# Blocks of 128 rows, four at a time, in a mixture-of-experts layer, and 24 of its 64 sums placed inside the next attention

## The chip, the cores and the metric

The kernel runs on one NeuronCore of a Trainium2 chip, as one program. A core has a matrix engine (TensorE, PE in the rows), a vector engine (VectorE, DVE), a scalar engine (ScalarE, ACT), GpSimd (POOL), and SyncE (SP), which here only issues transfers. Each engine works through its own list of instructions in order and waits on semaphores; the order of a list is fixed when the program is built. The metric is the device time of one execution in microseconds. All arithmetic is in 32-bit floats.

## What is computed

Two decoder layers on 4 sequences of 1024 rows with 256 columns, each stage followed by a residual sum and a layer norm:

```python
x = ln(x + retention(x));  x = ln(x + cross_attention(x, ctx));  x = ln(x + ffn_64_experts(x))
x = ln(x + linear_attention(x)); x = ln(x + cross_attention(x, ctx)); x = ln(x + ffn_8_experts(x))

def ffn_64_experts(x):                   # the first feed-forward, which the change touches
    probs = softmax(x @ router_w + router_b)
    tw, ti = top_k(probs, 8); tw = tw / sum(tw)
    routed = sum over the row's 8 experts e of tw[e] * (silu(x @ w1[e] + b1[e]) @ w2[e] + b2[e])
    shared = sum over 2 experts of silu(x @ sw1 + sb1) @ sw2 + sb2
    return routed + shared
```

w1[e] is 256 x 64 and w2[e] is 64 x 256; the shared experts have 512 hidden columns each.

## The kernel before

Four phases follow each other: attention 0 (retention and cross-attention), feed (the 64 experts), attention 1, and gated (the 8 experts). Rows go through in 8 steps of 512 (128 rows of each sequence).

**Lists.** At the end of each step of attention 0, the "rank" job gives each of a row's 8 experts a place in the DRAM list `lists`, in pages of R0 = 256 rows that belong to one expert each. GpSimd writes every row to its 8 places (line 488 and, for the last step, 1426). Because every expert has a page open, 192 pages stand for 4096 x 8 rows: 128 full pages and 64 for the open ones. Blocks of the list are zeroed beforehand by 24 transfers of 2 MB (lines 396 to 397), which SP issues in the first rounds of attention 0 and a few in each later one.

**Feed.** `feed_order()` writes out one list of jobs that all engines follow. The jobs are:

- "pair" j, of 96: two pages (512 rows). SP loads them in two transfers of 256 KB (`load_pair`), three pairs ahead, PE turns them (line 1570, eight 128x128 pieces) into one bank per page, VectorE copies one page's bank to SBUF and ScalarE the other's (`turn_out`), PE multiplies by w1 (line 1582: 4 products of 256 rows by 64 columns, the two pages on two halves of the columns of the array), ScalarE applies silu, PE multiplies by w2 (line 1593: 4 products of 256 columns, the two pages on two halves of the rows of the array), ScalarE copies both banks out (`rows_out`) and SP stores them to `results` (line 1371). VectorE fetches each expert's w1 and w2 into small tiles (`stage`, lines 1489 to 1491), one pair ahead.
- "unit" n, of 65: a 1/8 of one step of the shared experts (PE lines 1605 and 1614). After 8 of them, "base" adds the result to the step's residual in `acc` on VectorE.
- "weigh": the gate values of one step are picked out (VectorE, 6 jobs per step).
- "sum" n, of 64 (8 per step): GpSimd gathers one expert result for each of 512 rows with 4 indirect transfers of 128 KB from `results` (`gather`, line 1294), 3 sums ahead, and VectorE adds them with their weights to `acc` (line 1308). The gather of a step's first sum waits until the stores of all pairs that may hold its rows are done: pairs 0 to 39 for step 0 and 8 more for each later step. After 8 sums follow the norm ("norm", VectorE) and a store of `acc` to `mid`.

The first 18 units come before pair 0. Pairs 0 to 39 have 6 units among them; from pair 42 on each pair has one sum, and most have one unit. The order holds a sum until its step's base is done. 53 of the 64 sums are in feed; the last 11 are "late" jobs in attention 1, three at its start and the others behind jobs named in `with_late` (its first three rounds). Attention 1 is a pipeline of rounds, of about 51 us each once it is full; each round works on one step of each stage. On GpSimd it has the two norm scalings ("ln1", "ln2", lines 449 to 452), an addition (line 479) and the writing of rows to the next lists (line 495).

## Time and profile before

| | us |
|---|---|
| median of 3 runs | 2417.74 |
| lowest and highest | 2409.01, 2421.12 |
| the profiled execution | 2405.62 |
| its span on the core | 2403.8 |
| attention 0, from the trace | 0 to about 756 |
| feed up to the first product by w1 | 756 to 880 |
| feed, from there to the first load of attention 1 | 880 to 1479 |
| attention 1 | 1479 to about 1962 |
| gated | 1962 to 2404 |

A row of the page or of an answer gives times in microseconds and durations of one instruction in nanoseconds. "L1582" is a line of the program. The part in brackets behind a row is how long the engine sat idle before it and what it was then released by. PEclk is the share of TensorE's full clock that was granted: 0.50 is 1.2 GHz and 1.00 is 2.4 GHz.

### The profile page before, as it was taken

Reading aid. Unit: us, or ns where it says so; the run is one execution under the profiler, and the core shown is the slowest. Engines: PE = TensorE matmul, PEld = TensorE weight load, DVE = VectorE, ACT = ScalarE, POOL = GpSimd, SP = SyncE. Lnnn points to the kernel's source line nnn. Section 1 sums busy time; section 2 is a strip of 40 time slices with the busy share of each in tenths; the row PEclk is TensorE's granted clock in tenths of the full one; section 3 lists DMA queues with packets and bytes.
Section 4 is the critical chain, followed back from the end, with each engine's and each line's share of the span. In section 5 each row is a group of like instructions: output and inputs, shape, how many; then the busy total and the mean of one; then the engine's idle time right before and its main releaser. Section 6 shows DMA issues by size and latency. Waiting matters only on the chain.

```text
span 2403.8 us, 48732 instructions
## 1 busy us (share of the span) xinstructions
PE 1890.7 (79%) x19529; PEld 1446.0 (60%) x19529; DVE 1189.5 (49%) x2878; ACT 615.9 (26%) x1019; POOL 770.9 (32%) x896
## 2 busy tenths in 40 slices
PE   4897876876752599977689895699988749999995
PEld 2674654654641266644356553477767639999995
DVE  3464543633532037645545444656655543565654
ACT  0231211211210135533323332144333311111110
POOL 0013335235327400045565445312232220123223
PEclk9997977877765699988789997788888769999998
DMA  9513423324325948866767666221110041223332
GB/s 337 195 50 117 144 90 126 126 69 158 126 95 193 254 136 276 281 205 205 252 223 250 198 206 223 101 98 37 46 56 35 28 138 55 71 87 97 100 91 75
DMA packets 241420, 339.60 MB, mean 141 GB/s; under 512 B 28475, under 2 KB 168495, under 8 KB 240431
## 3 DMA queue, kind: packets, MB, share of 16 engines
q1 hardware_dynamic: 208607, 245.74, 31.1%
q0 software_dynamic: 32592, 90.74, 11.9%
q8 instruction: 159, 2.61, 0.4%
q14 instruction: 62, 0.51, 0.1%
HBM read 161.41 MB, written 174.98 MB: 140 GB/s over the span
## 4 chain that ended last, share of the span: by engine, by line
PE 66%; issue 10%; another core or an unknown queue 7%; DVE 7%; ACT 4%; DMA 3%; POOL 1%; SPq 1%; DVEq 1%; POOLq 0%; ACTq 0%
PE d_gp L1942 5%; PE d_up L1942 5%; PE d_yp L1954 5%; PE e_sp_h L1605 4%; PE bank L1069 4%; PE e_sp_y L1614 4%; PE wide L1054 3%; PE e_yp L1593 3%; PE wide L1057 3%; PE e_hp L1582 3%; PE bank L1077 3%; PE e_xp L1570 2%; PE wide L1041 2%; PE bank L889 2%
## 5 line engine op out<-in xcount | busy, mean ns | idle before, releaser
L1294 POOL DMA_INDIRECT big<-results,slots x256 | 252.7, 987 | 437.4 <-DMA results<-e_y 314.4
L738 DVE RECIPROCAL rden<-bank 128x256 f32<-128x256 f32 x64 | 112.3, 1754 | 177.4 <-PE bank L1069 176.3
L488 POOL DMA_INDIRECT lists<-big,slots x160 | 154.6, 966 | 102.7 <-DVE slots L830 54.4
L449 POOL TENSOR_TENSOR rs<-mv,eps 128x4 f32<-128x4 f32 x32 | 6.4, 201 | 533.6 <-DVE mv L595 533.5
L546 ACT ACTIVATE pt<-wide 77x2048 f32<-77x2048 f32 x64 | 119.9, 1874 | 205.6 <-PE wide L1057 170.9
L1605 PE MATMUL e_sp_h<-e_sx,e_sw 128*128 128x512 f32 x256 | 138.3, 665 | 25.9 <-issue 21.3
L1439 DVE COPY e_xt<-e_xp 128x512 f32<-128x512 f32 x96 | 66.0, 687 | 174.4 <-remote 109.9
L1570 PE MATMUL e_xp<-e_ident,e_x 128*128 128x128 f32 x768 | 111.0, 285 | 46.5 <-issue 25.2
L1942 PEld LDWEIGHTS d_gp<-d_xt,d_ws 128*128 128x128 f32 x1136 | 139.5, 194 | 4.5 <-issue 1.0
L1593 PE MATMUL e_yp<-e_w2s,e_ht 64*128 64x256 f32 x768 | 125.9, 425 | 20.5 <-ACT e_y L1445 11.7
L1942 PE MATMUL d_gp<-d_xt,d_ws 128*128 128x128 f32 x1136 | 140.1, 277 | 0.6 <-issue 0.6
L1942 PE MATMUL d_up<-d_xt,d_ws 128*128 128x128 f32 x1136 | 139.4, 276 | 0.0
L1954 PE MATMUL d_yp<-d_wd,d_h 128*128 x568 | 134.2, 379 | 0.0
L1570 PEld LDWEIGHTS e_xp<-e_ident,e_x 128*128 128x128 f32 x768 | 89.9, 145 | 73.7 <-issue 53.6
L731 DVE TENSOR_REDUCE peak<-wide 128x16 f32<-128x1232 f32 x64 | 92.2, 1441 | 84.2 <-PE wide L1041 43.9
L1942 PEld LDWEIGHTS d_up<-d_xt,d_ws 128*128 128x128 f32 x1136 | 133.5, 193 | 0.0
L1445 ACT ACTIVATE e_y<-e_yp 128x512 f32<-128x512 f32 x192 | 105.4, 595 | 92.3 <-PE e_yp L1593 48.9
L1614 PEld LDWEIGHTS e_sp_y<-e_sw,e_sh 128*128 128x128 f32 x512 | 99.3, 195 | 49.1 <-issue 38.6
L1614 PE MATMUL e_sp_y<-e_sw,e_sh 128*128 128x256 f32 x512 | 125.1, 386 | 3.5 <-issue 3.3
L1582 PE MATMUL e_hp<-e_xt,e_w1s 128*64 128x256 f32 x768 | 111.2, 408 | 20.0 <-issue 10.9
L1842 ACT ACTIVATE d_gate<-d_gp 128x512 f32<-128x512 f32 x71 | 42.4, 597 | 324.7 <-PE d_gp L1942 324.7
L1057 PE MATMUL wide<-peak_t,sel 32*77 32x128 f32 x2048 | 119.6, 297 | 6.9 <-issue 6.8
(270 smaller groups left out, 3745.7 us busy)
## 6 DMA issues: line engine op xcount, KB each, us to landing
lists<-zero SPq DMA_DIRECT2D x24, 2048.0 KB, 15.7
e_x<-lists SPq DMA_DIRECT2D x192, 256.0 KB
results<-e_y SPq DMA_DIRECT2D x192, 256.0 KB
d_x<-lists SPq DMA_DIRECT2D x71, 128.0 KB
results<-d_y SPq DMA_DIRECT2D x71, 128.0 KB
e_w<-in_L_w SPq DMA_DIRECT2D x2, 4096.0 KB
x<-in_x SPq DMA_DIRECT2D x8, 512.0 KB, 5.5
xt<-in_x_t SPq DMA_DIRECT2D x32, 128.0 KB, 3.4
```

What stands on the lines that cost most here:

```text
L488: pool.indirect_dma_start(out=lists, out_offset=bass.IndirectOffsetOnAxis(ap=slots[:, b, i, k:k + 1], axis=0), in_=z2[i % 3][:, b, :], in_ ...
L546: empties(nc.scalar.activation(pt[0:CTX, p % 2].rearrange("k (j n) -> k j n", j=4), ps[0:CTX], ACT.Exp, scale=score_scale), job)
L738: step(nc.vector.reciprocal(rden[:, p % 2], ps[:, KC * P:]))
L1057: ins = mm(out[0:CTX, r, n * P:(n + 1) * P], sel[quarter(r), n], peak_t[quarter(r), toks(p)], start=False, stop=True, skip_group_check=True)
L1294: pool.indirect_dma_start(out=picked[:, c % NG, b, :], out_offset=None, in_=results[0:(PAGES_OF_STEP[s] + 1) // 2 * 2 * R0, :], in_offset= ...
L1570: ins = tr(xp[h][:, (t * KC + c) * P:(t * KC + c + 1) * P], x[:, j % NX, h, t, c * P:(c + 1) * P], ident[:])
L1582: ins = mm(hp[h * H0:(h + 1) * H0, 0:R0], w1s[:, j % NW, h, c], xt[:, j % 2, h, c], start=c == 0, stop=c == KC - 1)
L1593: ins = mm(yp[h][:, t * DM:(t + 1) * DM], ht[lanes, j % 2, t * P:(t + 1) * P], w2s[lanes, j % NW, 0:DM], start=True, stop=True)
L1605: ins = mm(sp_h[:], sw1[:, c, u * P:(u + 1) * P], sx[:, s % 2, c], start=c == 0, stop=c == KC - 1)
L1614: ins = mm(sp_y[b // 2][:, b % 2 * DM:(b % 2 + 1) * DM], sh[:, n % 2, b * P:(b + 1) * P], sw2[:, u], start=u == 0 and b % 2 == 0, stop=u = ...
L1942: ins = mm(out[T % 2][:, a * P:(a + 1) * P], ws[:, T % NW, n, c, a * P:(a + 1) * P], xt[:, T % 2, c], start=c == 0, stop=c == KC - 1)
L1954: ins = mm(yp[T % 2][:, 0:DM], h[:, T % 2, c * P:(c + 1) * P], wd_flat[:, bass.ds(e * (HC * DM) + c * DM, DM)], start=c == 0, stop=c == HC ...
```

## The change

Pages have 128 rows (R0 = P) and there are 320 of them, handled as 80 "quads" of four pages, again 512 rows each; `lists` and `results` shrink from 49152 to 40960 rows and the zeroing from 24 to 20 transfers of 2 MB. The SBUF layout of a quad puts 256 rows (two pages) in each half, 64 rows of either page in each 128x128 piece. So each product by w1 has 128 rows where it had 256, and each by w2 has 64 rows of output where it had 128: eight of each kind per quad, for four of each per pair. ScalarE alone copies the turned rows out, in one instruction of 1024 columns, and copies the results out in one instruction as well; silu is two instructions of 128 columns each. VectorE fetches four experts per quad. Loads and stores of a quad are one transfer of 512 KB each.

The shared experts' sums get a tile of their own (`base`), which SP sends to `mid` ("send"), and loads the next step's residual into once that has landed. `load_base` on GpSimd reads it back into `acc` behind the gather of each step's first sum, and `acc` has two tiles for three. The order is new as well: units 18 to 33 stand in quads 1 to 23, from quad 24 on every second quad has one unit, sums run from quad 26 on, 40 of them, and 24 are late: three at the start of attention 1, the others in its first five rounds. The load of the second half of the last phase's weights moves from round 4 to round 7 of attention 1.

```diff
-R0 = 2 * P
-PAIRS0 = (NT * K0 // R0 + E0) // 2
-ROWS0 = 2 * PAIRS0 * R0
+R0 = P
+QUADS0 = -(-(NT * K0 // R0 + E0 - 1) // 4)
+ROWS0 = 4 * QUADS0 * R0
+CLEAR = 16
...
-    behind = [("x0t", 0, 1), ("sig", 0, 0), ("tri", 0, 1), ("num", 0, 1), ("ct", 0, 0), ("wo", 0, 1), ("q", 0, 1),
-              ("mx", 0, 1), ("mx", 0, 3)]
+    behind = [("x0t", 0, 1), ("sig", 0, 0), ("tri", 0, 1), ("num", 0, 1), ("ct", 0, 0), ("wo", 0, 1)]
+    for i in range(4):
+        behind += [("q", i, 1), ("mx", i, 1), ("mx", i, 3), ("num", i + 1, 1)]
...
-                if not first and n == 4:
+                if not first and n == 7:
...
-LATE = STEPS * K0 - 11
+LATE = STEPS * K0 - 24
...
+    units(FIRST_UNITS)
+    for j in range(QUADS0):
+        order.append(("quad", j))
+        if to_send:
+            order.append(("send", to_send.pop()))
         if j < begun:
-            units(1 if j % 6 == 5 else 0)
+            if j:
+                weights(1)
+            units(0 if j % 3 == 0 else 1)
         else:
-            units(1)
+            weights(1)
+            units(1 if j % 2 else 0)
         if j >= begun + 2:
             sums(1)
...
-            pool.wait_ge(stored[s % NA], 16 * (s // NA))
-            pool.dma_start(acc[s % NA], by_step[s * P:(s + 1) * P]).then_inc(acc_in[s % NA], 16)
+            pool.wait_ge(base_sent, 16 * (s + 1))
+            if s >= NA:
+                pool.wait_ge(stored[s % NA], 16 * (s // NA))
+            pool.dma_start(acc[s % NA], out_by_step[s * P:(s + 1) * P]).then_inc(acc_in[s % NA], 16)
...
+            if k == 1:
+                load_base(pool, s)
...
+            def load_rows(s):
+                if s:
+                    sp.wait_ge(base_sent, 16 * s)
+                sp.dma_start(base, by_step[s * P:(s + 1) * P]).then_inc(base_in, 16)
+
+            def send_base(s):
+                sp.wait_ge(sy_used, s + 1)
+                sp.dma_start(out_by_step[s * P:(s + 1) * P], base).then_inc(base_sent, 16)
...
+            def turn_out(j):
+                act.wait_ge(x_full, j + 1)
+                move(xt[:, j % 2].rearrange("p h t c n -> p h (t c n)"), xp[:]).then_inc(xt_done, 1)
...
+                for a in range(2):
+                    rows = slice(a * H0, (a + 1) * H0)
+                    for c in range(KC):
+                        for h in range(2):
+                            ins = mm(hp[h * H0:(h + 1) * H0, a * R0:(a + 1) * R0].rearrange("p (t n) -> p t n", t=2),
+                                     w1s[:, j % NW1, h, a, c], xt[:, j % 2, h, :, c, rows], start=c == 0,
+                                     stop=c == KC - 1)
...
                 for t in range(2):
+                    for a in range(2):
+                        rows = slice(a * H0, (a + 1) * H0)
+                        for h in range(2):
+                            lanes = slice(h * H0, (h + 1) * H0)
+                            ins = mm(yp[rows, h, t * DM:(t + 1) * DM], ht[lanes, j % 2, a, t * H0:(t + 1) * H0],
+                                     w2s[lanes, j % NW2, a, 0:DM], start=True, stop=True)
```

The next two pieces are PE's list in the middle of feed, of the program before (one pair, then the start of the next) and of the changed one (one quad). e_xp is the bank that rows are turned into, e_hp takes the products by w1 and e_yp those by w2.

```order
L1570 MATMUL e_xp<-e_ident,e_x 128x128 [waits e_xt_done0,e_x_in1]
L1570 MATMUL e_xp<-e_ident,e_x 128x128 x3
L1570 MATMUL e_xp<-e_ident,e_x 128x128 [waits e_xt_done1]
L1570 MATMUL e_xp<-e_ident,e_x 128x128 x3
L1582 MATMUL e_hp<-e_xt,e_w1s 64x256 [waits e_xt_done1,e_h_done,e_xt_done0,e_staged]
L1582 MATMUL e_hp<-e_xt,e_w1s 64x256 x3
L1593 MATMUL e_yp<-e_w2s,e_ht 128x256 [waits e_y_done0,e_h_done]
L1593 MATMUL e_yp<-e_w2s,e_ht 128x256 [waits e_y_done1]
```

```order
L1597 MATMUL e_xp<-e_ident,e_x 128x128 [waits e_xt_done,e_x_in2]
L1597 MATMUL e_xp<-e_ident,e_x 128x128 x7
L1610 MATMUL e_hp<-e_xt,e_w1s 64x128 [waits e_h_done,e_xt_done,e_staged]
L1610 MATMUL e_hp<-e_xt,e_w1s 64x128 x7
L1624 MATMUL e_yp<-e_w2s,e_ht 64x256 [waits e_y_done,e_h_done]
L1624 MATMUL e_yp<-e_w2s,e_ht 64x256 x7
```

Products by w1 go from 4 of 256 rows to 8 of 128, those by w2 from 4 with 128 rows out to 8 with 64; the waits per half become one wait.

The next two pieces are SP's list between the first shared rows and the first pair or quad, before and now (e_sx are rows for the shared experts, mid<-big is "send", big<-res a residual, e_x the rows of a pair or quad):

```order
L1374 DMA big<-res 128x4x256 [waits scattered1_0,scattered0_0]
L1366 DMA e_x<-lists 128x512 [waits e_put]
L1366 DMA e_x<-lists 128x512 x5
L1358 DMA e_sx<-res_t 128x2x128 [waits e_sh_full]
L1358 DMA e_sx<-res_t 128x2x128 x3
```

```order
L1375 DMA e_sx<-res_t 128x2x128 [waits e_sh_full]
L1375 DMA e_sx<-res_t 128x2x128 x3
L1394 DMA mid<-big 128x4x256 [waits e_sy_used]
L1390 DMA big<-res 128x4x256 [waits e_base_sent]
L1381 DMA e_x<-lists 128x2x512 [waits e_put,scattered1_0,scattered0_0]
```

What moved is that the load of the first quads now stands behind two sends and the wait for their landing.

On GpSimd, one full round of attention 1, before and after (rs is the norm scaling, x1b the addition, lists<-x_1 the writing of rows, big<-results a gather of a late sum):

```order
L449 TENSOR_TENSOR rs<-mv,eps 128x4 [waits mv2_done_1]
L450 TENSOR_TENSOR rs<-mv,minus 128x4 [waits pool_step]
L451 TENSOR_TENSOR rs<-rs,half 128x4
L452 TENSOR_TENSOR rs<-rs 128x4 [waits pool_step]
L495 DMA lists<-x_1,slots 49152x256 [waits slot_done_1]
L495 DMA lists<-x_1,slots 49152x256 x7
L449 TENSOR_TENSOR rs<-mv,eps 128x4 [waits mv1_done_1]
```

```order
L497 DMA lists<-x_1,slots 40960x256 [waits slot_done_1]
L497 DMA lists<-x_1,slots 40960x256 x7
L1312 DMA big<-results,slots 128x256 [waits e_summed]
L1312 DMA big<-results,slots 128x256 x3
L1312 DMA big<-results,slots 128x256 [waits e_summed]
L1312 DMA big<-results,slots 128x256 x3
L1290 DMA mid<-big 128x4x256 [waits e_out_done]
L1312 DMA big<-results,slots 128x256 [waits e_summed]
L1312 DMA big<-results,slots 128x256 x3
L451 TENSOR_TENSOR rs<-mv,eps 128x4 [waits mv1_done_1]
```

Up to four gathers per round now stand between the writing of rows and the next norm scaling, in rounds 2 to 5.

## Rows read from the trace of the kernel before

**Rows 1.** The page, its first line.
```profile
span 2403.8 us, 48732 instructions
```

**Rows 2.** Stretches: length, busy time per engine, clock, DMA share, GB/s.
```profile
core 0: us, PE busy (x) PEld busy (x) DVE busy (x) ACT busy (x) POOL busy (x), PEclk, DMA share, GB/s
880.00:1040.00 160.00, 151.38 (x1064) 98.43 (x1062) 111.94 (x247) 89.69 (x169) 0.00 (x0) 1.00 0.82 280
1040.00:1476.00 436.00, 352.85 (x1783) 218.41 (x1783) 208.57 (x571) 142.37 (x260) 237.04 (x246) 0.88 0.66 213
...
1132.00:1152.00 20.00, 7.60 (x25) 4.20 (x26) 4.35 (x12) 3.20 (x6) 12.85 (x14) 0.50 0.45 138
1160.00:1180.00 20.00, 14.03 (x108) 8.80 (x104) 13.64 (x43) 10.19 (x20) 7.15 (x8) 1.00 0.93 303
```

**Rows 3.** Timeline of PE: a pair and a unit at the full clock.
```profile
1340.04 1.04 PE L1570 MATMUL e_xp<-e_ident,e_x 128*128 128x128 f32 x8
1341.00 1.08 PE L1582 MATMUL e_hp<-e_xt,e_w1s 128*64 128x256 f32 x8
1342.02 1.13 PE L1593 MATMUL e_yp<-e_w2s,e_ht 64*128 64x256 f32 x8
1343.08 1.98 PE L1605 MATMUL e_sp_h<-e_sx,e_sw 128*128 128x512 f32 x4
1344.90 1.89 PE L1614 MATMUL e_sp_y<-e_sw,e_sh 128*128 128x256 f32 x8
1346.63 1.04 PE L1570 MATMUL e_xp<-e_ident,e_x 128*128 128x128 f32 x8
```

**Rows 4.** Timeline of SP: stores of pairs 42, 50, ... 90; attention 1's first load.
```profile
1050.93 0.32 SPq L1371 DMA_DIRECT2D results<-e_y  x1
1110.85 0.81 SPq L1371 DMA_DIRECT2D results<-e_y  x2
1171.12 0.81 SPq L1371 DMA_DIRECT2D results<-e_y  x2
1229.28 0.81 SPq L1371 DMA_DIRECT2D results<-e_y  x2
1289.44 0.81 SPq L1371 DMA_DIRECT2D results<-e_y  x2
1357.58 0.81 SPq L1371 DMA_DIRECT2D results<-e_y  x2
1423.97 0.81 SPq L1371 DMA_DIRECT2D results<-e_y  x2
...
1479.10 0.37 SPq L372 DMA_DIRECT2D x<-mid  x1
```

**Rows 5.** Groups of instructions, 1040 to 1476: gathers on POOL, sums on DVE.
```profile
L1294 POOL DMA_INDIRECT big<-results,slots x224 | 221.2, 988 | 416.6 <-DMA results<-e_y 314.4 <-issue 71.5 <-DVE big L1308 30.6
L1308 DVE SCALAR_TENSOR_TENSOR big<-big,weights 128x256 f32<-128x256 f32 x212 | 88.6, 480 | 23.5 <-DMA big<-results,slots 16.7 <-issue 5.6
```

**Rows 6.** The chain that ended last, start of the pairs (start, length, what).
```profile
880.27 1.01 PE e_hp L1582 x8
...
886.94 4.07 DMA e_x<-lists
```

**Rows 7.** Timeline of PE in attention 1: small products side by side.
```profile
1608.89 0.70 PE L1009 MATMUL bank<-v,sigk 128*64 128x65 f32 x8
...
1618.42 1.08 PE L1069 MATMUL bank<-pt,vals 77*32 77x128 f32 x32
1619.31 1.06 PE L1069 MATMUL bank<-pt,ones 77*32 77x128 f32 x32
```

**Rows 8.** Timeline of DVE in one round of attention 1.
```profile
1652.46 0.19 DVE L749 COPY lg<-bank 128x32 f32<-128x32 f32 x1 [4.32 <-PE bank L1085]
...
1670.36 0.69 DVE L589 TENSOR_TENSOR x<-bank,x 128x512 f32<-128x512 f32 x1 [4.58 <-PE bank L1023]
```

**Rows 9.** Timeline of POOL in the same round.
```profile
1649.99 0.96 POOL L495 DMA_INDIRECT lists<-x,slots  x1 [0.30 <-issue]
1673.86 0.20 POOL L449 TENSOR_TENSOR rs<-mv,eps 128x4 f32<-128x4 f32 x1 [22.90 <-DVE mv L595]
```

More of the change, by code:

```diff
@@ L328, in blanks @@
         def blanks(i):
-            most = [(NB * P * K0 * (n + 1) // R0 + E - 1) // 8 + 1 for n in range(STEPS)]
+            most = [(NB * P * K0 * (n + 1) // R0 + E - 1) // CLEAR + 1 for n in range(STEPS)]
             return range(most[i - 1] if i else 0, most[i])
@@ L1144, in sums @@
         for _ in range(n):
-            if eighth[0] < STEPS * K0 and ("base", eighth[0] // K0) in order:
+            if eighth[0] < STEPS * K0:
                 order.append(("sum", eighth[0]))
@@ L1149, in sums, with weights @@
                 eighth[0] += 1
-    units(18)
-    for j in range(PAIRS0):
-        order.append(("pair", j))
-        if 0 < j <= 6 * STEPS:
-            order.append(("weigh", j - 1))
+    def weights(n):
+        for _ in range(n):
+            if weigh[0] < 6 * STEPS:
+                order.append(("weigh", weigh[0]))
+                weigh[0] += 1
+    units(FIRST_UNITS)
+    for j in range(QUADS0):
+        order.append(("quad", j))
+        if to_send:
+            order.append(("send", to_send.pop()))
         if j < begun:
-            units(1 if j % 6 == 5 else 0)
-        else:
-            units(1)
+            if j:
+                weights(1)
+            units(0 if j % 3 == 0 else 1)
+        else:
+            weights(1)
+            units(1 if j % 2 else 0)
         if j >= begun + 2:
@@ L1164, in feed_order @@
         sums(1)
+    if to_send:
+        order.append(("send", to_send.pop()))
     sums(STEPS * K0)
-    return [job for job in order if job[0] not in ("sum", "norm") or job < (job[0], LATE // K0 if job[0] == "norm" else LATE)]
+    return [job for job in order if job[0] not in ("sum", "norm") or job < (job[0], (LATE - 5) // K0 if job[0] == "norm" else LATE)]
 def feed_phase(nc, sems, shared_sems, d, w1, w_in, lists, page_ends, results, slots, weights, last_x2, last_slots, src, src_t, dst,
@@ L1300, in add_up @@
             s, k = n // K0, n % K0
[L1301 removed]
+            if k == 0:
+                dve.wait_ge(acc_in[s % NA], 16 * (s // NA + 1))
             if n:
@@ L1349, in late_on_vector @@
                 norm(dve, STEPS - 1)
-            if n == STEPS * K0 - K0 + 4:
-                norm(dve, STEPS - 2)
+            if n < STEPS * K0 and n % K0 == 4:
+                norm(dve, n // K0 - 1)
         @block.sync
@@ L1529, in _ @@
                     pair = slice(n % 6 // 3 * 2, n % 6 // 3 * 2 + 2)
-                    place, cw = (routed[:, s % 2, a].rearrange("p (b e) -> p b e", b=NB)[:, pair] for a in range(2))
+                    place, cw = (routed[:, a].rearrange("p (b e) -> p b e", b=NB)[:, pair] for a in range(2))
                     if n:
@@ L1631, in _ @@
                         shared_out(n - 1)
-                if kind == "pair":
+                if kind == "quad":
                     if n == 0:
```

247 lines of the change are left out of this document (116 added, 131 removed).

## The prediction

> **What bounds the kernel now.** I read the stretches first, then timelines. The span is 2403.8 us [rows 1], and 1.8 us more lie around it in the profiled execution (2405.6), whose sum I make; the median is 12.1 us above it. Only feed and attention 1 change their order, so these two count.
>
> Feed's pairs have two parts. Up to the first sum PE is nearly always busy, at the full clock, while DMA moves 280 GB/s [rows 2]. A pair costs PE 3.04 us (1340.04 to 1343.08) and a unit 3.55 us (1343.08 to 1346.63) [rows 3]. From 880.27 [rows 6] to the store of pair 42 at 1050.93 [rows 4] PE has 43.5 pairs and 9 units, 132 + 32 = 164 us, and the trace says 170.7: PE sets this part, with 6.5 us of waits.
>
> Once sums run, that is over. The stores of pairs 42, 50, 58, 66, 74, 82 and 90 are 59.9, 60.3, 58.2, 60.2, 68.1 and 66.4 us apart [rows 4]. PE's work in these steps of eight pairs differs widely: pairs 50 to 57 have no unit (24.3 us), the last three steps have eight (8 x 3.04 + 8 x 3.55 = 52.7 us). Even without units a step takes 60 us, so something other than PE sets a floor. In it lie the gathers: busy and issue time of (221.2 + 71.5) / 56 sums = 5.23 us per sum, 41.8 us per step, and GpSimd waits for result stores too [rows 5]. And while gathers come in a burst, everything slows: from 1132 to 1152 DMA moves 138 GB/s and PE is busy 7.6 of 20 us, at 1.2 GHz, after it had idled; with few gathers, DMA reaches 303 GB/s [rows 2]. So eight sums cost about 60 us of feed whatever PE has to do beside them. That is the number that matters most here.
>
> **The change, part by part.** *Fewer blocks.* Before, 96 pairs of 512 rows; now 80 quads of 512. Sixteen times a pair's work goes. What it is worth depends on where it falls: before sums begin, 3.04 us each; in steps with sums, perhaps nothing by itself.
>
> *A quad on PE.* The turning is as before. Products by w1 are 8 of 128 rows for 4 of 256: equal columns streamed, twice the weight loads. Products by w2 stream 256 columns each, 8 for 4, and equal time needs four of them abreast, on quarters of the array; the trace has none of that form. Bounds: 0 if four run abreast, 1.06 us per quad (a second 1342.02 to 1343.08 [rows 3]) if two do. The nearest rows are 32 records with four column groups: 0.89 us (1618.42 to 1619.31), 28 ns each, where a unit's 256-column records, one after the other, take 1.73 / 8 = 216 ns, so 108 for 128 columns [rows 7, 3]. Four do run abreast there, and I take 0. For w1, eight records with 64 weight columns on all rows take 0.70 us at half the clock [rows 7], hence at most 0.70 us for sixteen at the full one; doubling the loads costs nothing I can see. The trace shows two records for each product.
>
> The Trainium skill says against this (TensorE: Matmul & The Clock Gate, Packing small matmuls) that a weight load overlaps a running product only where the row groups differ, which w1's do not. By that rule the eight added loads would lie open; the row with 64 columns on all 128 rows speaks against it, and the time it would give is that of rival 2. On w2 the skill (TensorEngine Tiling, Tiling Modes) has four independent 64 x 64 tiles that load and multiply in parallel, which agrees with my choice; no row here shows that form.
>
> *Copies.* ScalarE takes over VectorE's half. It was busy 89.7 us in 160 for 41 pairs, 2.2 us per pair; VectorE 111.9, 2.7 [rows 2]. With the other half ScalarE comes to 2.8 to 2.9, below the 3.04 of PE; VectorE loses one copy and gains four small ones, about even. The cover is PE's pair time; a quad with unit has more of it. Price 0, bounds 0 and 0.3 us per quad.
>
> *Start.* The first quad's load now stands behind the second "send" and its landing, which waits for base 1. Two landings of about 4.07 us [rows 6] follow each other, and before, the path from base to the first product covered some 2 of these 8. I take +6, bounds 0 and 10; PE waits for it with nothing queued but quads.
>
> *Up to the store of quad 26.* 27.5 quads and 17 units (18 to 34): 83.6 + 60.4 + the same 6.5 = 150.5 us, for 170.7.
>
> *Steps with sums.* Forty sums in feed for 53, so five steps for six. PE has 8 x 3.04 + 4 x 3.55 = 38.5 us in each, between the 24.3 and the 52.7 that gave 60.3 and 60.2; I take 60, 300 us in all, for 373.0. Each step has extra on GpSimd and SP: the residual read back behind the first gather, and SP waits for a send to land (4.07 us) with the next load and store behind it; three quads are loaded ahead, which covers it. Gathers alone give the lower bound of 41.8 plus waiting, the 68.1 of the dearest step the upper.
>
> *The end.* Before, from the store of pair 90 to attention 1's first load 55.1 us [rows 4], in which PE has 4.5 pairs and 5 units, 31.4 us; 23.7 are waits, with one step's first gathers in them. Now 12.5 quads and 9.5 units, 38.0 + 33.7 = 71.7; three gathers and no sum come in here, so I take half the waits, 12, and 3.5 because the last store stands behind the last send: 87.2.
>
> Feed from the first product: 6 + 150.5 + 300 + 87.2 = 543.7, for 1479.10 - 880.27 = 598.8 [rows 4, 6]. Gain 55.1.
>
> *Zeroing and the prologue.* 8 MB less in all and one residual load less before the first quad; PE was not waiting for the former. Gain 2, bounds 0 and 8.
>
> *Attention 1.* Thirteen more sums, 4 x 0.48 = 1.9 us of VectorE each [rows 5], plus one more step's statistics and two norms, about 30 us. In the first two rounds GpSimd's gathers already stand before the first norm scaling; there is one more (5.23), a store that waits for VectorE's norm, and a load: +9, bounds 5 and 20. In rounds 2 to 5 four sums stand per round. VectorE sits idle 4.32 and 4.58 us behind the second and the fourth of the four places [rows 8], so three of the four find cover; the one behind the counting of pages does not wholly: 1.5 us x 4 = +6, bounds 0 and 30. GpSimd is idle 22.90 us between writing rows and the next scaling [rows 9], enough for three gathers (15.7). If that cover is gone, scaling comes late and ScalarE, then PE, wait.
>
> Sum: -55.1 - 2 + 15 = -42; 2405.6 - 42 = 2363.6 in a profiled execution, 2376 as a median.
>
> **Rivals.**
> 1. *The floor follows the work.* The 60 us could be half PE: slow stretches at 1.2 GHz, and PE's work is what catches up. For it: the last two steps, 68.1 and 66.4, have much work. Against: 24.3 and 52.7 us of work both gave 60. With steps of 50, -50: 2326.
> 2. *Small products are not abreast.* +1.06 us per quad where PE sets the time, 27.5 + 12.5 = 40 quads: +42, the steps still under their floor at 47 us of work: 2418. The skill's rule on weight loads would end here too.
> 3. *Steps get longer.* One sum per quad and quads that come closer put more DMA beside each gather, and the sum now waits for the residual's landing as well; VectorE waits, and the fetch of experts behind it. At 68 us per step, +40: 2416.
> 4. *The other side: late gathers before the norms.* In attention 1 GpSimd runs its list in order. If the gathers end after the scaling is ready, each of the thirteen added ones lies on the path. It decides where a round's gathers exceed the 22.90 us; they need 15.7 at the least, and a sum late on VectorE uses the rest. 13 x 5.23 = 68 for the 6 counted: +62, 2438.
> That it doesn't do what it says is excluded for the block count, which is fixed in the program; in rivals 2 and 3 its worth is gone.
>
> **How the numbers follow.** Forecast 0.52 (its own range 2350 to 2405: steps of 55 to 65, attention -9 to +4 around its 15), rival 1 0.16, rival 2 0.12, rival 3 0.12, rival 4 0.08. About 0.5% (12 us) is what a measurement of this kernel can tell from no change. Faster by more, below 2405.7: forecast, rival 1 and a third of a quarter, 0.04, of rivals 2 and 3, 0.72. Within: the rest of these two, 0.19 after 0.01 is moved out at the top. Slower, above 2429.8: rival 4 and that 0.01, 0.09. The range for 8 in 10 reaches from rival 1 to the top of rivals 2 and 3, 2322 to 2425; rival 4 and the outer part of rival 1 are outside.
>
> **What would show it.** First product by w1 near 886; quads 3.04 us apart where no unit stands; w2's sixteen records in about 1.06 us (2.1 means rival 2). The store of quad 26 150 us later, then five steps of 60 us by the stores of quads 34 to 66 (50 is rival 1, 68 rival 3). Attention 1's first load near 1422. GpSimd's wait before a round's first scaling still above 0; at 0 it is rival 4. What would make all this wrong: a floor that was not the gathers' but the pairs' own transfers, which fewer and larger ones would lower, or units that fill PE's gaps in the first 24 quads less well than they add up.

## The result and the profile after

The changed kernel takes 2429.42 us (median of 11 runs, 2423.74 to 2440.55), the kernel before 2411.17 beside it (11 runs): ratio 1.008, 95% interval 1.0057 to 1.0104. It is 0.8% slower, where 2376 and "faster" had been forecast. The profiled execution took 2433.02 us; its first line answers [rows 1].

```profile
span 2431.2 us, 50552 instructions
```

First SyncE's timeline, which answers [rows 4]: the stores of quads 1, 26, 34, 42, 50, 58, 66 and 80, the last "send", attention 1's first load and the first load of gated.

```profile
896.35 0.36 SPq L1385 DMA_DIRECT2D results<-e_y  x1
1034.50 0.36 SPq L1385 DMA_DIRECT2D results<-e_y  x1
1104.52 0.36 SPq L1385 DMA_DIRECT2D results<-e_y  x1
1176.54 0.36 SPq L1385 DMA_DIRECT2D results<-e_y  x1
1239.84 0.36 SPq L1385 DMA_DIRECT2D results<-e_y  x1
1317.38 0.36 SPq L1385 DMA_DIRECT2D results<-e_y  x1
1375.31 0.36 SPq L1385 DMA_DIRECT2D results<-e_y  x1
...
1460.26 0.36 SPq L1394 DMA_DIRECT2D mid<-big  x1
1460.66 0.51 SPq L1385 DMA_DIRECT2D results<-e_y  x1
1464.92 0.36 SPq L374 DMA_DIRECT2D x<-mid  x1
...
1985.54 0.34 SPq L1798 DMA_DIRECT2D d_ident<-in_ident  x1
```

The steps of eight quads are 70.0, 72.0, 63.3, 77.5 and 57.9 us apart, 340.8 in all, 68.2 on average. Counting the stores again turned up a slip in the prediction: the rows in [rows 4] that it calls pairs 50, 58, ... 90 are stores 49, 57, ... 89 (two transfers each), so its first step holds seven pairs. By right numbers the six steps from store 42 to 90 take 379.6 us, 63.3 each.

| stretch | before | forecast | after |
|---|---|---|---|
| first product by w1, start and prologue | 880.3 | 884.3 | 889.4 |
| from it to the store of quad 26 | | 150.5 | 145.1 |
| five steps with sums | | 300 | 340.8 |
| from there to attention 1's first load | | 87.2 | 89.6 |
| attention 1's first load at | 1479.1 | 1422 | 1464.9 |
| attention 1 | 482.7 | 497.7 | 520.6 |
| gated, to the end of the span | 442.0 | 442.0 | 445.6 |

(Gated begins at 1961.84 before.) Feed ends 14.2 us earlier for 57.1 forecast with the prologue, attention 1 takes 37.9 us more for 15, gated 3.6 more for 0: +27.4 in the profiled pair, +18.3 in the medians. Against the forecast, the loss has two places: the steps with sums and attention 1.

How far one profile can be trusted for a stretch: e1 below has the changed kernel's order up to quad 65, and its five steps take 331.8 us for 340.8; e10 and e12 share their order too, with 354.1 and 367.8. So a difference of 9 to 14 us in the steps of two profiles shows nothing by itself.

**A quad on TensorE** is as forecast. Its timeline, for [rows 3]:

```profile
893.12 1.10 PE L1610 MATMUL e_hp<-e_xt,e_w1s 128*64 128x128 f32 x16
894.14 1.09 PE L1624 MATMUL e_yp<-e_w2s,e_ht 64*64 64x256 f32 x16
895.16 1.98 PE L1635 MATMUL e_sp_h<-e_sx,e_sw 128*128 128x512 f32 x4
896.99 1.89 PE L1644 MATMUL e_sp_y<-e_sw,e_sh 128*128 128x256 f32 x8
898.71 1.04 PE L1597 MATMUL e_xp<-e_ident,e_x 128*128 128x128 f32 x8
```

Sixteen records of either kind take 1.1 us, as eight did, so rival 2 is out. The four products by w2 do run abreast, which is what the Trainium skill (TensorEngine Tiling, Tiling Modes) has of its 64 x 64 tiles. The rule of the Trainium skill against w1's added weight loads (TensorE: Matmul & The Clock Gate, Packing small matmuls) does not show: 1.10 us for the 1.08 of before.

**Steps with sums.** The stretches of the changed kernel, with and without a row of gathers, and the five steps as a whole (for [rows 2]):

```profile
core 0: us, PE busy (x) PEld busy (x) DVE busy (x) ACT busy (x) POOL busy (x), PEclk, DMA share, GB/s
1038.00:1072.00 34.00, 11.97 (x74) 7.63 (x73) 12.74 (x39) 3.53 (x7) 22.80 (x24) 0.68 0.49 153
1072.00:1105.00 33.00, 30.57 (x260) 20.33 (x260) 21.72 (x65) 17.98 (x28) 11.10 (x11) 0.92 0.72 236
...
1034.50:1375.30 340.80, 249.54 (x1856) 158.06 (x1856) 176.70 (x577) 117.20 (x180) 182.02 (x183) 0.80 0.66 214
```

While GpSimd issues 24 gathers from 1038 to 1067, the other engines all but stop: TensorE runs 74 records in 34 us, then 260 in the next 33. The groups of 1040 to 1465 (for [rows 5]) give GpSimd 169.9 + 90.6 = 260.5 us of busy and issue time for 166 transfers, 6.3 us per sum where it was 5.23, and have VectorE wait 15.8 us for the residual:

```profile
L1312 POOL DMA_INDIRECT big<-results,slots x166 | 169.9, 1023 | 110.7 <-issue 90.6 <-DVE big L1327 19.7 <-DMA results<-e_y 0.3
L1327 DVE SCALAR_TENSOR_TENSOR big<-big,weights 128x256 f32<-128x256 f32 x160 | 66.9, 479 | 28.3 <-DMA big<-mid 15.8 <-DMA big<-results,slots 9.2 <-issue 3.0
```

How the stop looks from inside, on TensorE:

```profile
1046.23 1.69 PE L1624 MATMUL e_yp<-e_w2s,e_ht 64*64 64x256 f32 x16
1047.86 1.97 PE L1597 MATMUL e_xp<-e_ident,e_x 128*128 128x128 f32 x8
1053.27 1.02 PE L1610 MATMUL e_hp<-e_xt,e_w1s 128*64 128x128 f32 x8 [3.45 <-issue]
...
1056.72 0.37 PE L1610 MATMUL e_hp<-e_xt,e_w1s 128*64 128x128 f32 x1 [0.93 <-issue]
1058.14 0.37 PE L1610 MATMUL e_hp<-e_xt,e_w1s 128*64 128x128 f32 x1 [1.05 <-issue]
1059.54 0.37 PE L1610 MATMUL e_hp<-e_xt,e_w1s 128*64 128x128 f32 x1 [1.03 <-issue]
1061.64 0.37 PE L1610 MATMUL e_hp<-e_xt,e_w1s 128*64 128x128 f32 x1 [1.73 <-issue]
1063.74 0.59 PE L1610 MATMUL e_hp<-e_xt,e_w1s 128*64 128x128 f32 x2 [1.73 <-issue]
1072.03 1.98 PE L1624 MATMUL e_yp<-e_w2s,e_ht 64*64 64x256 f32 x16 [7.70 <-ACT e_y L1465]
```

on ScalarE:

```profile
1070.86 1.02 ACT L1465 ACTIVATE e_y<-e_yp 128x1024 f32<-128x1024 f32 x1 [17.74 <-remote]
```

and on VectorE:

```profile
1070.91 1.02 DVE L1519 COPY e_w2s<-e_w 64x257 f32 x4 [12.51 <-remote]
```

Products that wait for nothing in the profile start one by one, 1.4 or 2.1 us apart. Both other engines wait for the same thing, the product of L1624 that began at 1046.23 and is recorded as done at 1047.9, and both go on at 1070.9. The trace's semaphore events, which no view prints, put its release 22.9 us behind its recorded end; in the 24 quads before the first gather such a release comes 0.04 us behind it. Fifteen releases of w2's products come over 1 us late in feed, 117 us in all.

**Attention 1.** The first result row block is stored 139.4 us after the first load, before 115.4; the next three stores add 10.7, the rest 3.2. Rows for [rows 9], of GpSimd in the first round:

```profile
1505.94 0.82 POOL L1290 DMA_DIRECT2D mid<-big  x1 [18.24 <-DVE big L1348]
1517.38 0.81 POOL L1296 DMA_DIRECT2D big<-mid  x1
1533.63 0.21 POOL L451 TENSOR_TENSOR rs<-mv,eps 128x4 f32<-128x4 f32 x1
```

and of VectorE there:

```profile
1520.67 0.15 DVE L597 BATCH_NORM_AGGREGATE mv<-stats 128x2 f32<-128x6 f32 x1
1522.25 1.70 DVE L1327 SCALAR_TENSOR_TENSOR big<-big,weights 128x256 f32<-128x256 f32 x4 [1.43 <-DMA big<-mid]
```

The statistics are ready at 1520.8; GpSimd, held 18.24 us by the store of step 4 and then busy with gathers, scales at 1533.63 without a wait of its own. That is rival 4's picture, in round 0 instead of rounds 2 to 5. (In the kernel before, too, GpSimd scales in round 0 without a wait of its own, but 55.1 us after the first load instead of 68.7.) In the next four rounds GpSimd still waits 4.72, 10.20, 2.28 and 6.91 us before its first scaling, for 12.14, 30.00, 22.90 and 22.66 before.

### The profile page after: what moved, and what is told of

The parts are those of the page before. It is cut to its first block, busy times and chain, and to the rows that moved or that the text cites. A ratio compares the mean times of both kernels' runs of the same rounds, so it can differ in the third digit from the quotient of the medians.

```text
span 2431.2 us, 50552 instructions
## 1 busy us (share of the span) xinstructions
PE 1868.7 (77%) x20427; PEld 1444.5 (59%) x20427; DVE 1166.2 (48%) x3042; ACT 623.0 (26%) x955; POOL 780.3 (32%) x899
## 4 chain that ended last, share of the span: by engine, by line
PE 64%; another core or an unknown queue 9%; issue 9%; DVE 8%; ACT 3%; DMA 3%; POOL 1%; SPq 1%; DVEq 1%; POOLq 0%; ACTq 0%
PE d_gp L1972 5%; PE d_up L1972 5%; PE d_yp L1984 5%; PE e_sp_h L1635 5%; PE bank L1071 4%; PE e_sp_y L1644 4%; PE wide L1056 3%; PE e_yp L1624 3%; PE e_hp L1610 3%; PE wide L1059 3%; PE e_xp L1597 3%; PE bank L1079 2%; PE bank L891 2%; PE wide L1043 2%
## 5 line engine op out<-in xcount | busy, mean ns | idle before, releaser
L1312 POOL DMA_INDIRECT big<-results,slots x256 | 258.6, 1010 | 367.8 <-DMA results<-e_y 215.8
L1610 PE MATMUL e_hp<-e_xt,e_w1s 128*64 128x128 f32 x1280 | 110.3, 302 | 49.0 <-issue 28.6
L1624 PE MATMUL e_yp<-e_w2s,e_ht 64*64 64x256 f32 x1280 | 111.6, 428 | 25.4 <-issue 14.6
L1610 PEld LDWEIGHTS e_hp<-e_xt,e_w1s 128*64 128x64 f32 x1280 | 80.2, 148 | 76.5 <-issue 54.6
L1841 POOL DMA_INDIRECT d_picked<-results,slots x64 | 63.5, 992 | 184.2 <-DMA results<-d_y 171.6
L1327 DVE SCALAR_TENSOR_TENSOR big<-big,weights 128x256 f32<-128x256 f32 x256 | 106.9, 479 | 32.0 <-DMA big<-mid 17.2
L1597 PE MATMUL e_xp<-e_ident,e_x 128*128 128x128 f32 x640 | 95.8, 292 | 31.8 <-issue 16.2
```

What stands on the lines that cost most here:

```text
L1312: pool.indirect_dma_start(out=picked[:, c % NG, b, :], out_offset=None, in_=results[0:-(-PAGES_OF_STEP[s] // 4) * 4 * R0, :], in_offset=ba ...
L1597: ins = tr(xp[:, h, (t * KC + c) * P:(t * KC + c + 1) * P], x[:, j % NX, h, t, c * P:(c + 1) * P], ident[:])
L1610: ins = mm(hp[h * H0:(h + 1) * H0, a * R0:(a + 1) * R0].rearrange("p (t n) -> p t n", t=2), w1s[:, j % NW1, h, a, c], xt[:, j % 2, h, :, c ...
L1624: ins = mm(yp[rows, h, t * DM:(t + 1) * DM], ht[lanes, j % 2, a, t * H0:(t + 1) * H0], w2s[lanes, j % NW2, a, 0:DM], start=True, stop=True)
```

## The experiments

All ratios are to the kernel before, run beside it on the same chip, with 95% intervals. "Front" is from the first store to that of quad 26, "steps" the five steps of eight quads after it (quads 27 to 66, wherever the sums stand), "tail" from there to attention 1's first load, all from one profile each (us).

| kernel | ratio | front | steps | tail | attention 1 |
|---|---|---|---|---|---|
| changed | 1.0080 | 138.1 | 340.8 | 89.6 | 520.6 |
| e1 11 late sums | 1.0112 (1.0078 to 1.0146) | 138.0 | 331.8 | 138.0 | 485.2 |
| e3 sums from 34 | 0.9969 (0.9939 to 0.9998) | 137.8 | 307.3 | 95.8 | 517.3 |
| e4 residual early | 1.0122 (1.0054 to 1.0190) | 137.8 | 350.3 | 87.6 | 516.6 |
| e5 one at a time | 0.9921 (0.9893 to 0.9949) | 136.3 | 291.4 | 116.0 | 528.0 |
| e6 units back | 0.9913 (0.9882 to 0.9944) | 136.8 | 356.3 | 52.0 | 524.0 |
| e7 e6 and sums from 34 | 0.9986 (0.9959 to 1.0013) | 128.3 | 336.2 | 80.3 | 527.9 |
| e8 no gathers | 0.9593 (0.9533 to 0.9653) | 136.2 | 231.9 | 88.5 | 526.9 |
| e9 table early | 1.0091 (1.0056 to 1.0125) | 136.4 | 340.1 | 91.1 | 531.6 |
| e10 e6 and e9 | 0.9863 (0.9822 to 0.9903) | 121.1 | 354.1 | 53.8 | 525.9 |
| e11 e10, two at a time | 0.9856 (0.9814 to 0.9899) | 120.0 | 357.7 | 52.4 | 523.4 |
| e12 e10, 16 late | 0.9900 (0.9859 to 0.9940) | 119.6 | 367.8 | 75.1 | 508.1 |
| e14 half the gathers | 0.9772 (0.9743 to 0.9802) | 136.2 | 266.2 | 92.6 | 531.7 |
| e15 e10, sums from 29 | 0.9767 (0.9743 to 0.9791) | 120.0 | 321.7 | 52.8 | 525.4 |
| e16 plain loads | 0.9708 (0.9682 to 0.9734) | 137.3 | 245.0 | 88.9 | 524.8 |
| e17 sums from 29 | 0.9976 (0.9952 to 1.0000) | 138.0 | 316.7 | 91.5 | 521.5 |
| e18 e10, sums from 30 | 0.9843 (0.9796 to 0.9889) | 109.3 | 334.1 | 68.8 | 515.7 |

### What in the gathers costs time: e8, e14, e16

```diff
+            for b in range(NB if issued(c) else 0):       # e8; e14: NB // 2 of the NB
...
+                if NG <= c < LATE:                         # e16
+                    pool.dma_start(picked[:, c % NG, b, :], results[b * P:(b + 1) * P, :]).then_inc(got[c % NG], 16)
```

> The changed kernel without the transfers of gathers 4 to 39: GpSimd keeps its waits and VectorE its sums (of stale rows), so 144 of 160 gathers' transfers in feed are left out and with them part of the result. Theory A (the gathers' rows slow the other engines): steps of eight quads fall from 68 us to near TensorE's 38.5, at most 45, feed ends 115 to 150 us earlier: 2280 to 2315. Theory C (the sums on VectorE, their place in its list or SyncE's sends set the step): steps stay above 55 us.

> The changed kernel with two of the four transfers of gathers 4 to 39 (half the rows of a sum are stale, so the result is not the reference's). None costs 43.5 us a step, all cost 68. If the cost goes with the number, a step takes 54 to 58 us and the time is 0.98 to 0.99 of before. If the releases come late only in long rows, which two transfers per sum (2.6 us of GpSimd's time per quad) no longer make, the steps are 44 to 48 us, 0.96 to 0.97 of before.

> The changed kernel with gathers 4 to 39 fetched by plain transfers of the same size (128 rows of 1 KB each, always the first rows of the results, so the result is not the reference's), issued by GpSimd at the same places with the same waits. If the bytes and the place in GpSimd's list make the steps long, they stay at 62 to 68 us and the time within 1% of the changed kernel's (1.008 of before). If it is the indirect kind of transfer, the steps fall to the 41 to 47 us of the kernel without gathers, no release of TensorE comes more than 1 us late, and the time goes to 0.96 to 0.97 of before.

The five steps without gathers (e8), to set beside the row 1034.50:1375.30 above, whose columns they have:

```profile
1048.60:1280.50 231.90, 206.40 (x1859) 140.87 (x1857) 175.79 (x580) 118.85 (x180) 35.79 (x40) 0.94 0.71 235
```

and with plain loads (e16):

```profile
1041.40:1286.40 245.00, 207.42 (x1856) 142.54 (x1856) 174.65 (x579) 118.97 (x180) 113.76 (x183) 0.92 0.87 298
```

The same TensorE records take 231.9 us without gathers (46.4 a step, 43.3 behind the first; theory A), 245.0 with plain loads of the same bytes, 340.8 with gathers. Plain loads move 298 GB/s in place of 214 and cost 13 us; so all but 13 of the 108.9 us lie neither in the bytes nor in the sums nor in SyncE's list. Late releases of w2's products fall from 15 (117 us) to 3 (18 us) in e8 and 4 (20 us) in e16, and all of these lie beside the gathers that the two kernels keep: in e16 at 1039.1, 1053.8, 1280.8 and 1288.8 us, with its gathers at 1037.4 to 1059.4 and 1277.2 to 1293.0. Beside plain loads none is over 1 us late. Of the 108.9 us between e8 and the changed kernel, 43.1 are busy time (249.54 less 206.40 for the same records, at a granted clock of 0.80 for 0.94) and the rest is idle. Plain loads and gathers take the same kind of queue with the same load: in these five steps q0, software_dynamic, moves 26.68 MB in 9278 packets in e16 and 26.75 MB in 9312 in the changed kernel. Two things go with the kind. GpSimd issues four plain loads in 2.1 to 2.4 us, four gathers in 5.0; and the plain loads read the same first 512 rows of `results` each time, the gathers rows from all over it. So e16 alone parts the indirect kind neither from GpSimd's longer work on it nor from the scattered addresses. Half the gathers cost 0.0179 of the 0.0487 that all cost (0.9772, 1.0080 less 0.9593), 37%. That points to a cost that grows faster than the number, but the intervals (0.0067 either way on the first difference) do not exclude a half. Its steps, 71.5 us for the first and 45.2 to 51.3 for the others, fit neither of its two theories whole.

### The size of the products: e2

```diff
+                for a in range(2):
+                    rows = slice(a * P, (a + 1) * P)
...
+                        for a in range(2):
+                            at = t * P + a * H0
+                            ins = mm(yp[h][a * H0:(a + 1) * H0, t * DM:(t + 1) * DM], ht[lanes, j % 2, at:at + H0],
```

> The kernel before with each product by w1 cut into two of 128 rows and each by w2 into two of 64 rows out, so that TensorE has the quad's 24 products for the pair's 16 and nothing else changes. Theory A: while GpSimd issues gathers one behind the other, every engine starts only about one instruction in 0.7 us or slower (in the changed kernel from 1054 to 1066 us TensorE's records of L1610 stand 0.7, 1.4 or 2.1 us apart with no wait), so what counts in that time is the number of instructions: the steps of eight pairs with sums get longer, from 63 to about 68 us, +20 to +40 in all, and the part without sums stays at 3.04 us per pair. Theory B: the steps are set by the gathers and the wait for the stores alone, and the smaller products cost nothing anywhere: the time stays within 5 us of before. A third case, products by w2 not abreast, would show in the part without sums, 1.06 us per pair.

Measured: ratio 1.0109 (1.0079 to 1.0140), +26 us. Stores 1 to 42 take 172.6 us for 165.9, the six steps 400.4 for 379.6, the tail 51.7 for 48.5. The six steps of the kernel before:

```profile
1051.00:1430.60 379.60, 302.37 (x1545) 188.01 (x1544) 185.29 (x512) 123.54 (x226) 201.67 (x210) 0.87 0.67 215
```

and of e2:

```profile
1057.50:1457.90 400.40, 328.35 (x2305) 206.99 (x2305) 187.92 (x514) 123.43 (x225) 198.31 (x208) 0.85 0.64 204
```

Finer products of the same columns cost 0.16 us a pair in the part without sums and 3.5 us a step (66.7 for 63.3) among the gathers, as theory A has it. That brings pairs to the steps of the changed kernel (68.2) and of e1 (66.4). The total is clear of noise, the split is not: one of the six, 84.1 us for 57.3, holds more than the whole 20.8, and the other five together take 316.4 us for 322.4.

### The halves of the change: e1, e12

```diff
-    for i in range(4):
-        behind += [("q", i, 1), ("mx", i, 1), ("mx", i, 3), ("num", i + 1, 1)]
-LATE = STEPS * K0 - 24
+LATE = STEPS * K0 - 11
```

> The changed kernel with 11 late sums as before (53 in feed) instead of 24. It separates the two halves of the change. In the changed kernel attention 1 takes 38 us longer than before (520.6 for 482.7) and feed ends only 14 us earlier. If the 24 late sums are the cause of the 38 us, attention 1 goes back to about 483 to 488 here, and feed gets the 13 sums back: these then stand on quads that had none, at the price of a step (68 us for 8 sums less the 38 us of PE work that is there anyway, so about +49). Sum about 2440. If attention 1 is longer for another reason (the blocks of the list, the base tile), it stays near 520 and the time goes to about 2475. If sums on the last 13 quads are nearly free, the time falls below 2411, and the late sums were the whole fault.

> As the one with units and table load, with 16 late sums for 24. Eight sums leave attention 1, where thirteen were worth 35.4 us (485.2 for 520.6), so attention 1 is 13 to 25 us shorter, near 500; feed gets eight gather groups more, at 2.95 to 3.06 us each (e1: 38.4 us for 13; without gathers: 110 us for 36): 24 us longer. So within 0.4% of the one with 24 either way. If the first two rounds of attention 1 hold most of the cost (22 of the 38 us arose there), they stay: 516, and the time is 15 us above.

With 11 late sums attention 1 is back at 485.2, feed's end moves from 1464.9 to 1503.4: 35.4 us against 38.4, or 2.7 and 3.0 us per sum. (The tail is 48.4 us longer, the steps, whose order is the same, 9.0 shorter.) Moving sums into attention 1 is an even trade. So is e12: 17.8 us less in attention 1 than e10, 0.9900 for 0.9863, intervals overlapping. The blocks with their order (e1) are by themselves 1.1% slower than before.

### Waits that look costly and are not: e4, e9

```diff
             if k == 0:
+                load_base(pool, s)
...
+                if kind == "weigh" and n % 6 == 5 and n // 6 + 1 < STEPS:
+                    sp.wait_ge(weighed, n)
+                    load_route(n // 6 + 1)
```

> The changed kernel with the residual read back into its tile ahead of the wait for the stores instead of behind the first gather of a step. VectorE's first sum of a step waited for that landing, 15.8 us in all over feed (group of L1327: 15.8 us behind big<-mid). If this wait is on the path (rival 3 in part), feed ends 10 to 16 us earlier: 2414 to 2420. If VectorE would have waited for the gather's rows anyway, or the gathers set the step, nothing changes: 2429 within 4.

> The changed kernel with the load of the next step's gate table issued one quad earlier. The change gave the table one tile for two; its load is issued by SyncE behind the store of a quad, and VectorE then waits for it: 7.7 to 17.7 us, once every six quads, with the copies of experts queued behind (nine waits; after the sums begin 7.7, 8.0 and 17.7 us). If these waits are on the path, the three to four behind the first gathers are worth about 3 to 5 us each: 10 to 20 us less than the changed kernel (0.8% slower than before becomes 0 to 0.4%). If TensorE's backlog covers them, as it does in the first 24 quads, nothing changes.

Neither gains anything (1.0122, 1.0091). VectorE's waits for the residual and, new with the change and absent from the prediction, for the gate table (7.7 to 9.4 us every six quads, and once 17.7) are covered by TensorE's backlog. The cover goes when the units do:

### Units among the gathers: e6, e10

```diff
-            units(0 if j % 3 == 0 else 1)
+            units(1 if j % 6 == 5 else 0)
...
-            units(1 if j % 2 else 0)
+            units(1)
```

> The changed kernel with its 47 units behind the first 18 placed as before: one in six of the first 24 quads (4 units), then one on every quad (12 fewer ahead of the sums, 4 more in each step with sums). The part without sums loses 12 x 3.55 = 43 us. Theory A (beside gathers TensorE gets its instructions and releases late, so few long products lose less there than many short ones; a unit has 12 products for a quad's 24): the steps grow by less than the 14.2 us of work, from 68 to 70 to 76, and the time falls to 2390 to 2415. Theory D (a step is a burst plus TensorE's whole work behind it): each step grows by the full 14 us, 82, and the time is 2430 to 2460.

> The units placed as before and the earlier table load together. With few units in the first 24 quads TensorE stood idle 5 us at each of four table loads (e6: 5.3 us at 937.9 behind a copy of an expert), so here the load is surely on the path: 15 to 25 us less than e6, whose ratio to before was 0.991; 0.981 to 0.985 expected. Without effect of the loads: 0.991.

Ratio 0.9913, 1.7% or 40 us less than the changed kernel. The five steps of e6:

```profile
1043.90:1400.10 356.20, 310.20 (x2073) 194.68 (x2074) 175.70 (x569) 131.60 (x201) 174.52 (x173) 0.90 0.66 212
```

Twenty more units, 71 us of work at the full clock (60.7 us of TensorE's busy time in the two rows, whose ends cut some off), lengthen them by 15.4 us, hardly more than two profiles of one order differ by. If count is what costs, e2 and e6 agree: 384 more products for 20.8 us and 240 for 15.4 are 0.05 and 0.06 us each. Theory A held, but not where I put the gain: the tail, free of units, falls from 89.6 to 52.0, while the front stays at 136.8 for its 12 fewer units. The first gathers come at 1019.5, before the store of quad 26 at 1043.9, so 24 us of this front are slowed by them, for 5 in the changed kernel. And the gate table stops VectorE:

```profile
934.51 1.23 DVE L1565 TENSOR_TENSOR big<-e_routed,e_slots_f 128x1024 f32<-128x1024 f32 x1 [7.92 <-DMA e_routed<-route]
```

and through its copies of experts TensorE:

```profile
937.90 1.98 PE L1610 MATMUL e_hp<-e_xt,e_w1s 128*64 128x128 f32 x16 [5.26 <-DVE e_w1s L1514]
```

With the load one quad earlier (e10) the front is 121.1 and the ratio 0.9863, less than hoped (0.981 to 0.985).

### Where the sums stand: e3, e17, e5, e11, e7, e15, e18

```diff
-        if j >= begun + 2:
+        if j >= begun + 10:            # e3, e5, e7; e15, e17: begun + 5; e18: begun + 6
...
+            if c:                      # e5; e11: two groups back
+                pool.wait_ge(got[(c - 1) % NG], 16 * NB * ((c - 1) // NG + 1))
```

> The changed kernel with the 40 sums of feed standing in quads 34 to 73 instead of 26 to 65; the number of late sums stays 24. No gather then waits for a store: each step's first gather finds its stores done some seven quads earlier. Theory A (a gather costs the other engines their instructions whenever it runs): the total of the steps hardly changes, since the same 160 gathers run beside the same quads; the time stays within 10 us of the changed kernel's 2429. Theory B (the loss is the wait for the stores and the catching up in a burst after it): the step falls from 68 us to the larger of the gathers' 42 us and TensorE's 38.5, at most 50, and feed ends 60 to 90 us earlier, 2340 to 2370.

> The changed kernel with nothing but its sums three quads later (quads 29 to 68). If the place of the sums is what shortens the rows of gathers (28 in a row before the first pause in the changed kernel, 16 and then 4 to 12 in e15) and acts by itself, this gains the 0.96% that it gained between e10 and e15: 0.998 of before. If it acts only where units stand among the gathers, the ratio stays near 1.005 to 1.008.

> The changed kernel with sums in quads 34 to 73 and, on top, each group of four gathers held until the four before it have landed, so that no more than four are under way. In the traces so far the release of TensorE's last product comes 3 to 23 us after its recorded end when gathers stand in a long row (after: product ended 1047.9, released 1070.8), and within 0.05 us otherwise. If it is the number of gathers under way that holds the release back, the late releases go away, PE's steps fall from 62 to about 45 to 50 us, and the time to 2340 to 2370, against 2407 without the hold. If it is the gathers' number in any order, the releases stay late in part and the hold only adds a landing (about 2 us) per sum: 2400 to 2440.

> As the one with units and table load, and a gather group waits until the group two before it has landed, so at most eight transfers are under way (four gave late releases of mostly 1.4 to 2.7 us, but a gather group then took 8.2 us and set the step at 66). If two groups keep GpSimd at 5.3 to 6 us per group and releases short, the steps fall by another 5 to 15 us each: 0.96 to 0.975 of before. If eight under way already hold the releases back, or the holding costs as much as it gives, it stays at the ratio of the one without the hold, 0.98 to 0.985, or above.

> Both edits at once: units placed as before and sums in quads 34 to 73. If the two gains come from different causes they add up: 22 us from the sums' place (measured) and what the units' place gives: 2370 to 2395 by theory A, 2405 to 2435 by theory D.

> The version with units placed as before and the earlier table load (0.986 of before), with its sums three quads later, in quads 29 to 68. Moving sums by eight quads gave 27 us of feed where units stood early, and cost 14 us where they stood among the gathers. If a later start helps only as far as GpSimd's waits for stores are shortened, three quads give 5 to 10 us: 0.982 to 0.985. If what counts is how much of TensorE's work stands beside gathers, the start costs what it frees: 0.986 to 0.990.

> The version of e15 with sums one more quad later (quads 30 to 69). A flat optimum gives 0.974 to 0.982. If it lies near 0.986 again, the result hangs on how the rows of gathers happen to fall, and no order can be chosen by rule.

In the changed kernel GpSimd waits for stores, then catches up with 28, 28, 20, 28 and 24 transfers without a pause of 1 us, the longest row of each step. Started later (e3, e17) its longest row is 24 and 20, and both gain 1%, between the theories of e3. Started from quad 29 with the units among the gathers (e15) no row is longer than 16; the steps are 64.3 us for e10's 70.8, and the ratio is 0.9767, the best of all and better than either theory had it (0.982 at the least), 2.3% faster than before with the full result. But the length of rows is not shown to be the cause, and it does not order the kernels: e12 and e7 have no row over 16 either and steps of 73.6 and 67.2 us, while the kernel before has rows of 32 and steps of 63.3. One quad later (e18) a row of 24 and two of 20 come back; 0.9843 lies between e15 and e10 and its interval reaches down to 0.9796, so whether quad 29 is lucky stays open. Eight quads later (e7) the gain was not to be had twice: 0.9986 for e6's 0.9913, since with sums up to quad 73 the tail is 80.3 for 52.0.

Holding every group until the one before has landed (e5) leaves, up to the store of quad 50, seven releases over 1 us late, none over 2.8 (two events are missing from this trace, so each release is matched with the next event). But a group then takes 8.1 us on GpSimd:

```profile
1250.22 1.06 POOL L1314 DMA_INDIRECT big<-results,slots  x1 [2.60 <-DMA big<-results,slots]
...
1258.34 1.10 POOL L1314 DMA_INDIRECT big<-results,slots  x1 [2.48 <-DMA big<-results,slots]
```

and eight of them, 65 us, set the steps (61.8, 69.2 and 64.3 from the third on). It gains 0.5% over e3, with intervals that overlap a little, as the second of its theories had it; holding two groups back (e11) does nothing over e10.

## Why the prediction was wrong

1. *A quad on PE, small products, ScalarE's copies*: right. 3.07 us per quad where no unit stands (store of quad 4 at 912.61, of quad 3 at 909.54), 145.1 us to the store of quad 26 for 150.5. Rival 2 is dead.
2. *Start*: +6 and -2 forecast, +9.1 measured for both together. GpSimd's last writing of rows to the list comes at 813.22 us for 816.89, and from it to the first product pass 76.1 us for 63.3 (76.3 to 81.8 in the other runs of the changed design). So the delay is right in kind but about 13 us, above its upper bound of 10, and the end of the prologue hides 4 of them.
3. *"So eight sums cost about 60 us of feed whatever PE has to do beside them"*: this is the step that failed, and with 40.8 us (68.2 a step for 60) it is most of the error. The two places where it leaned on evidence, 24.3 us of work and 52.7 us of work at equal length, were read as independence of work. e2 and e6 show what it was: long products pass through a row of gathers at little cost (e6: 71 us of work for 15.4), many short ones cost though they add no work (e2: 26 us in all). The change made the products shorter, which costs in the steps, and took units out of them, which saves little there and costs 3.55 us a unit in front. The 60 was low besides: 63.3 by right counting. So of the 8.2 us a step, 3.3 are the miscounted 60, 3.5 the shorter products by e2, whose split is rough, and the last 1.4 lie within what two profiles of one order differ by.
4. *Rival 3* gave 68 us a step and 40 us, which is what came, by luck, for its reasons fell: no wait for the residual (e4), no bytes beside the gathers (e16).
5. *The end*: 87.2 forecast, 89.6 measured.
6. *Attention 1*: +15 forecast with bounds 0 and 30, +37.9 measured, and e1 shows that the 13 sums alone make 35.4 of it. Mis-sized is the first term, +9 for rounds 0 and 1, bounds 5 and 20: it measured +24.0. I named the store's wait for VectorE's norm but gave it no price: it is 18.24 us, with twenty transfers and then the scaling queued behind it. Of the 24.0, 13.6 are there by the time of the scaling (68.7 us after the first load for 55.1); what makes the other 10.4 was not taken apart. Rounds 2 to 5 were +6 and measured +10.7 up to the fourth store.
7. *Gated* was held unchanged and took 3.6 us more. It is 441.9 and 440.4 with 11 and 16 late sums (e1, e12), 443.3 to 446.3 in all others of the changed design; why stays open.
8. *The gate table's single tile* was missed. It cost nothing in the changed kernel (e9) and 15 us of front once units moved (e6, e10).

## What to carry to other kernels

Before calling a stretch bound by something that is not the engine you change, vary the engine's instructions and not only its work: equal time at unequal work hid that count and length differed too. Put long instructions beside indirect gathers and many short ones elsewhere. Try the consumers a few blocks later: three quads gained 1.0% twice here (e17, and e15 over e10), though why is open. Moving work to a later phase that is tuned already is a trade to be measured at both ends: here 38.4 us bought 35.4.

## What the runs showed of the hardware

While GpSimd issues gathers one behind the other, instructions on other engines start late and releases come late. From 1052 to 1068 us DMA moved 86 to 116 GB/s in each 4 us, from 1056 on TensorE started one record in 1.4 to 2.1 us, and a release came 22.9 us late. Releases of w2's products over 1 us late in feed, in the kernels whose semaphore events are complete, with the longest delay, and GpSimd's longest row of gathers:

| kernel | late releases | us in all | longest delay | longest row |
|---|---|---|---|---|
| changed | 15 | 117 | 22.9 | 28 |
| e9 | 14 | 122 | 21.4 | 28 |
| e11 | 22 | 135 | 13.7 | 28 |
| e6 | 18 | 108 | 15.0 | 28 |
| e4 | 16 | 129 | 27.7 | 24 |
| e17 | 21 | 119 | 14.0 | 20 |
| e7 | 19 | 91 | 12.0 | 16 |
| e15 | 21 | 98 | 13.7 | 16 |
| e16 | 4 | 20 | 8.0 | 16 |
| e8 | 3 | 18 | 9.2 | 16 |

All fifteen of the changed kernel fall while gathers are issued, and those of e16 and e8 beside the few that these keep. With no row over 16 (e7, e15) none is over 13.7 us late, but they are late as often, and e11 has 13.7 with a row of 28. e17 has as much late time as the changed kernel and is 1.0% faster, so this sum is no measure of the whole.

What holds them is not shown. A product's recorded end is modelled, so it may be the product or its release that is late. It is hardly the loading of code: in the 30 us from 1037 one packet each moved in the two queues of instructions, with 0.3% of DMA's time. The view by DMA queue of that stretch (packets, MB, share of 16 engines):

```profile
q0 software_dynamic: 1248, 3.54, 40.0%
q1 hardware_dynamic: 834, 1.58, 15.1%
q8 instruction: 1, 0.02, 0.2%
q14 instruction: 1, 0.01, 0.1%
```

The Trainium skill (Runtime: NRT & Kernel Launch, Instruction fetch mechanics) has code arrive in blocks of 16 KiB, 256 instructions, mostly hidden. The packets of q8 have that size; its 165 in the run fit TensorE's 2 x 20427 instructions (160 blocks), which is why I take it for TensorE's. Between the packet at 1046.4 us and the next at 1083.1 TensorE ran 227 instructions, less than one block.
